# Attention operands kept whole in f32 instead of split into two f16 halves

### What is the reference?

```python
q = _rope((x @ Wq + bq).reshape(b, s, NQ, HD).transpose(0, 2, 1, 3))
k = _rope((x @ Wk + bk).reshape(b, s, NKV, HD).transpose(0, 2, 1, 3))
v = (x @ Wv + bv).reshape(b, s, NKV, HD).transpose(0, 2, 1, 3)
k, v = jnp.repeat(k, rep, axis=1), jnp.repeat(v, rep, axis=1)
scores = jnp.einsum('bhqd,bhkd->bhqk', q, k) / np.sqrt(HD)
allowed = (j <= i) & (i - j <= WINDOW)
weights = jax.nn.softmax(jnp.where(allowed, scores, -jnp.inf), axis=-1)
out = jnp.einsum('bhqk,bhkd->bhqd', weights, v)
...
for e in range(E):          # the experts, weights is zero but for a token's two
    h = jax.nn.silu(x @ w1[e]) * (x @ w3[e])
    out = out + h @ w2[e] * weights[:, e:e + 1]
```

### What was edited?

Queries (`q_s`), keys, values (`vals`, `valx`) and transposed probabilities (`pT`) become f32 tiles of the same bytes. GpSimd or VectorE writes the sum of the rotation straight into `q_s` or `keys`; the ScalarE copies and VectorE subtractions that made the halves of queries, keys and probabilities are gone. A value takes one VectorE operation instead of one on ScalarE and one on VectorE. The scores of a unit are 4 f32 matmuls of 128 columns instead of 12 in f16 (beside the mask's), the product with the values 2 f32 matmuls of 256 columns instead of 6 in f16. The shifted copy of the values goes in two DMAs instead of four, with the same bytes. The normed input, the projections, the attention output and the experts remain split.

```diff
-VAL_AT = {e: n for n, e in enumerate(e for e in ORDER if e[0] == "v")}
 ROPED = [e for e in ORDER if e[0] in "qk"]
-SPLIT = [e for e in ORDER if e[0] in ("q", "k", "ln")]
-NSPLIT = len(SPLIT)
+SPLIT = [e for e in ORDER if e[0] == "ln"]
+IN_AROT = [e for e in ORDER if e[0] in ("q", "k", "ln")]
...
-        keys = carve(NKV * 2 * KEYS).rearrange("p (g s n) -> p g s n", g=NKV, s=2)
+        keys = carve(NKV * 2 * KEYS).bitcast(f32).rearrange("p (g n) -> p g n", g=NKV)
...
         vals_flat = carve(2 * TILES * NKV * HD)
-        vals = vals_flat.rearrange("p (s t n) -> p s t n", s=2, t=TILES)
+        vals = vals_flat.bitcast(f32).rearrange("p (t n) -> p t n", t=TILES)
         valx_flat = carve(2 * TILES * NKV * HD)
-        valx = valx_flat.rearrange("p (s t n) -> p s t n", s=2, t=TILES)
+        valx = valx_flat.bitcast(f32).rearrange("p (t n) -> p t n", t=TILES)
...
-        q_s = sb("q_s", [P, 2, 2, TILES, HG, 64], f16)
+        q_s = sb("q_s", [P, 2, TILES, HG, 64], f32)
...
-        pT = sb("pT", [P, 2, 2, 512], f16)
+        pT = sb("pT", [P, 2, 512], f32)
...
+        def all_rotated(e):
+
+            upto = [o for o in ROPED if NTH[o] <= NTH[e]]
+            return sum(o in ON_POOL for o in upto), sum(o in ON_VECTOR for o in upto)
+
+        def arot_free(e):
+
+            before = IN_AROT[AROT_AT[e] - NA]
+            return (s_split_lo, SPLIT_AT[before] + 1) if before in SPLIT_AT else rotated(before)
+
+        def product(e):
+
+            return arot[:, AROT_AT[e] % NA, :]
+
+        def normed_at(e, s):
+
+            _, i, j = e
+            return hT[:, s, j, 512 * (i % 2):512 * (i % 2 + 1)]
+
+        def sum_of(e):
 
             kind, i, j = e
-            src = arot[:, SPLIT_AT[e] % NA, :]
+            parts = product(e), zrot[:, ROPED_AT[e] % NZ, :]
             if kind == "q":
-                return (q_s[:, i // 4 % 2, s, :, i % 4, :], src.rearrange("p (t q) -> p t q", q=64))
-            if kind == "k":
-                return keys[:, j, s, WINDOW + 512 * (i % 2):WINDOW + 512 * (i % 2 + 1)], src
-            return hT[:, s, j, 512 * (i % 2):512 * (i % 2 + 1)], src
+                return (q_s[:, i // 4 % 2, :, i % 4, :], *(v.rearrange("p (t q) -> p t q", q=64) for v in parts))
+            return (keys[:, j, WINDOW + 512 * (i % 2):WINDOW + 512 * (i % 2 + 1)], *parts)
+
+        def free_for_sum(e):
+
+            kind, i, j = e
+            if kind == "q":
+                return (s_mod_wide, 4) if i < 8 else (s_scored, i // 4 * 4 - 4)
+            last_use = PER_HALF * (i - 1) + HALF * j if i % 2 == 0 else PER_HALF * (i - 2) + HALF * j + 3
+            return (s_scored, last_use + 1) if i >= 2 else (s_pool_ready, POOL_READY - 1)
...
-                for s in range(2):
-                    sp.dma_start(valx[0:64, s, lo:hi, :], vals[0:64, s, lo:hi, :]
-                                 ).then_inc(s_vals_crossed[H % 2], 16)
-                    sp.dma_start(valx[64:P, s, first:hi, :], vals[64:P, s, first - 1:hi - 1, :]
-                                 ).then_inc(s_vals_crossed[H % 2], 16)
+                sp.dma_start(valx[0:64, lo:hi, :], vals[0:64, lo:hi, :]).then_inc(s_vals_crossed[H % 2], 16)
+                sp.dma_start(valx[64:P, first:hi, :], vals[64:P, first - 1:hi - 1, :]
+                             ).then_inc(s_vals_crossed[H % 2], 16)
...
-                    need = max(SPLIT_AT[("q", k + 3, 0)], SPLIT_AT[("k", h, g)])
-                    pe.wait_ge(s_split_lo, need + 1)
+                    pool_sums, vector_sums = all_rotated(max(("q", k + 3, 0), ("k", h, g), key=NTH.get))
+                    pe.wait_ge(s_rotated_pool, pool_sums)
+                    if vector_sums:
+                        pe.wait_ge(s_rotated, vector_sums)
                 bank = score[k % 2]
                 mm(bank[:, :], ident_b[:, :], masks[:, 1 if t == 0 else 0, :], start=True, stop=False)
                 for blk in range(2):
                     for hp in range(2):
                         cols = bank[:, (2 * blk + hp) * P:(2 * blk + hp + 1) * P]
 
-                        def kk(s):
-                            if blk:
-                                at = WINDOW + t * P
-                                return keys[:, g, s, at:at + P]
-                            v = keys[:, g, s, 0:P]
-                            return bass.AP(v.tensor, v.offset + WINDOW + t * P,
-                                           [list(v.ap[0]), [-WINDOW, 2], [1, WINDOW]])
-
-                        def qq(s):
-                            return q_s[:, k // 4 % 2, s, 2 * (t % HALF) + blk, 2 * hp:2 * hp + 2, :].rearrange(
-                                "p h q -> p (h q)")
-                        mm(cols, qq(0), kk(0), start=False, stop=False)
-                        mm(cols, qq(0), kk(1), start=False, stop=False)
-                        last = mm(cols, qq(1), kk(0), start=False, stop=(blk == 1 and hp == 1))
+                        if blk:
+                            kk = keys[:, g, WINDOW + t * P:WINDOW + (t + 1) * P]
+                        else:
+                            v = keys[:, g, 0:P]
+                            kk = bass.AP(v.tensor, v.offset + WINDOW + t * P,
+                                         [list(v.ap[0]), [-WINDOW, 2], [1, WINDOW]])
+                        qq = q_s[:, k // 4 % 2, 2 * (t % HALF) + blk, 2 * hp:2 * hp + 2, :].rearrange("p h q -> p (h q)")
+                        last = mm(cols, qq, kk, start=False, stop=(blk == 1 and hp == 1))
...
-                pe.wait_ge(s_pT_lo, k + 1)
+                pe.wait_ge(s_pT_done, k + 1)
                 if k >= 1:
                     pe.wait_ge(s_att_lo, k)
                 if k % PER_HALF == 0:
-                    pe.wait_ge(s_vals_crossed[h % 2], (h // 2 + 1) * 64)
+                    pe.wait_ge(s_vals_crossed[h % 2], (h // 2 + 1) * 32)
                 o_v = o_ps[:, :].rearrange("p (h n) -> p h n", h=HG)
                 for blk in range(2):
-                    v = vals_of[blk]
-                    last = three(o_v[:, :, blk * 64:(blk + 1) * 64],
-                                 lambda s: v[:, s, t, g * HD:(g + 1) * HD],
-                                 lambda s: pT[:, k % 2, s, blk * 256:(blk + 1) * 256].rearrange(
-                                     "p (h n) -> p h n", h=HG), True, True)
+                    last = mm(o_v[:, :, blk * 64:(blk + 1) * 64], vals_of[blk][:, t, g * HD:(g + 1) * HD],
+                              pT[:, k % 2, blk * 256:(blk + 1) * 256].rearrange("p (h n) -> p h n", h=HG),
+                              start=True, stop=True)
...
-                    A(pT[:, u % 2, 0, :], t_ps[:, :], ACT.Copy, scale=P_SCALE).then_inc(s_pT_hi, 1)
+                    A(pT[:, u % 2, :], t_ps[:, :], ACT.Copy, scale=P_SCALE).then_inc(s_pT_done, 1)
...
-                    elif e[0] == "v":
-                        act.wait_ge(s_ring_filled, NTH[e] + 1)
-                        if e[1] >= 2:
-
-                            act.wait_ge(s_att_ps, PER_HALF * (e[1] - 1))
-                            if e[1] % 2 == 0 and e[2] == 3:
-                                act.wait_ge(s_att_ps, PER_HALF * (e[1] - 1) + 1)
-                        A(vals[:, 0, e[1] % 2 * HALF + e[2], :], ring[NTH[e] % 2][:, :], ACT.Copy,
-                          scale=1 / W_SCALE).then_inc(s_val_hi, 1)
...
-                        if e[0] == "ln":
-                            act.wait_ge(s_ring_freed, NTH[e] + 1)
-                        else:
-                            turned_sum, value = rotated(e)
-                            act.wait_ge(turned_sum, value)
-                        if e == ("q", 0, 0):
-                            act.wait_ge(s_mod_wide, 4)
-                        if e[0] == "q" and e[1] >= 8:
-
-                            act.wait_ge(s_scored, e[1] // 4 * 4 - 4)
-                        if e[0] == "k" and e[1] >= 2:
-
-                            last_use = (PER_HALF * (e[1] - 1) + HALF * e[2] if e[1] % 2 == 0
-                                        else PER_HALF * (e[1] - 2) + HALF * e[2] + 3)
-                            act.wait_ge(s_scored, last_use + 1)
-                        dst, src = dest(e, 0)
-                        A(dst, src, ACT.Copy).then_inc(s_split_hi, 1)
+                        act.wait_ge(s_ring_freed, NTH[e] + 1)
+                        A(normed_at(e, 0), product(e), ACT.Copy).then_inc(s_split_hi, 1)
...
-                if e in SPLIT_AT and SPLIT_AT[e] >= NA:
-                    dve.wait_ge(s_split_lo, SPLIT_AT[e] - NA + 1)
+                if AROT_AT.get(e, 0) >= NA:
+                    before, value = arot_free(e)
+                    dve.wait_ge(before, value)
                 if kind in "kq":
                     col = bias_of(e)
                     half = (i if kind == "k" else i // PER_HALF) % 2
                     dve.wait_ge(s_swapped, ROPED_AT[e] + 1)
-                    last = S_(arot[:, SPLIT_AT[e] % NA, :], bank[:, :], bias_c[:, col:col + 1],
```

(65 more changed lines are left out.)

### What does the profiler show before the change?

One profiled execution on the slowest core, in us unless ns is written; L12 is line 12 of the kernel. 1 busy time (PEld: TensorE's weight loads), 2 busy tenths in 40 slices (PEclk: granted clock), 3 DMA queues, 4 the chain that ended last, 5 costly groups with the idle time before them and its releaser, 6 DMA issues.

```text
span 770.2 us, 13835 instructions
## 1 busy us (share of the span) xinstructions
PE 585.1 (76%) x4211; PEld 394.0 (51%) x4245; DVE 550.0 (71%) x945; ACT 483.8 (63%) x1223; POOL 380.5 (49%) x336
## 2 busy tenths in 40 slices
PE   4945998899897878898777777520799999999900
PEld 3423665566674655675445565320466666666600
DVE  5687988889989999888989877998233333333346
ACT  3758899899897877898777787743133333333321
POOL 1476568776566668577587541574022222222224
PEclk9969999999999999999999998855799999999965
DMA  9710020000100000200000054653111111111163
GB/s 328 231 46 0 2 56 1 1 1 1 43 7 2 1 29 28 56 2 1 0 29 29 1 169 160 205 186 109 33 53 49 53 54 49 54 52 50 41 200 127
DMA packets 35063, 48.93 MB, mean 64 GB/s; under 512 B 5310, under 2 KB 26176, under 8 KB 34753
## 3 DMA queue, kind: packets, MB, share of 16 engines
q1 hardware_dynamic: 31600, 39.85, 16.6%
q0 software_dynamic: 3408, 8.41, 3.1%
HBM read 32.63 MB, written 12.60 MB: 59 GB/s over the span
## 4 chain that ended last, share of the span: by engine, by line
DVE 30%; PE 30%; ACT 18%; issue 11%; DMA 4%; POOL 3%; SPq 3%; POOLq 0%; ACTq 0%; DVEq 0%
ACT exps L845 10%; DVE q_s L1125 5%; PE score L514 3%; DVE neg_max L1187 3%; DVE arot L1092 3%; PE o_ps L514 3%; PE o_ps L515 2%; PE o_ps L516 2%; PE t_ps L729 2%; PE score L515 2%; PE y L514 2%; PE score L516 2%; PE y L515 2%; PE y L516 2%; POOL routed L1364 2%
## 5 line engine op out<-in xcount | busy, mean ns | idle before, releaser
L1388 POOL TENSOR_TENSOR zrot<-zrot,sin_s 128x512 f32<-128x512 f32 x80 | 112.5, 1415 | 33.1 <-ACT zrot L822 33.1
L845 ACT ACTIVATE exps<-score,neg_max 128x128 f32<-128x128 f32 x256 | 90.5, 367 | 59.5 <-DVE neg_max L1187 59.2
L1427 POOL DMA_INDIRECT results<-q_s,hT x39 | 38.4, 985 | 161.0 <-ACT q_s L930 161.0
L1374 POOL TENSOR_TENSOR arot<-arot,zrot 128x512 f32<-128x512 f32 x65 | 86.3, 1328 | 53.9 <-DVE arot L1092 52.7
L1379 POOL TENSOR_TENSOR probs<-exps,inv_sum 128x256 f32<-128x256 f32 x64 | 61.0, 953 | 85.4 <-DVE inv_sum L1220 85.3
L514 PE MATMUL ring<-hT,region 128*128 128x512 f16 x160 | 64.0, 400 | 50.1 <-DVE arot L1092 45.2
L676 PE MATMUL y<-region,att 128*128 128x256 f16 x768 | 97.2, 278 | 0.7 <-DVE att L1211 0.7
L924 ACT ACTIVATE q_s<-t_ps 128x512 f16<-128x512 f32 x39 | 23.3, 597 | 103.6 <-PE t_ps L729 103.6
L676 PEld LDWEIGHTS y<-region,att 128*128 128x128 f16 x768 | 76.5, 100 | 11.3 <-DVE att L1211 0.9
L1315 DVE SCALAR_TENSOR_TENSOR q_s<-y,q_s 128x512 f32<-128x512 f32 x39 | 27.0, 691 | 61.7 <-PE y L516 61.7
L1300 DVE TENSOR_TENSOR q_s<-t_ps,q_s 128x512 f16<-128x512 f32 x39 | 27.0, 692 | 60.7 <-ACT q_s L924 60.7
(11 more groups left out here) (206 smaller groups left out, 1728.9 us busy)
## 6 DMA issues: line engine op xcount, KB each, us to landing
hT<-routed SPq DMA_DIRECT2D x39, 128.5 KB, 2.0
region<-results SPq DMA_DIRECT2D x16, 256.0 KB, 5.8
region<-region SPq DMA_DIRECT2D x12, 256.0 KB, 4.3
stage<-in_w SPq DMA_DIRECT2D x6, 512.0 KB, 5.5
hT<-in_w SPq DMA_DIRECT2D x6, 512.0 KB, 5.3
arot<-in_w SPq DMA_DIRECT2D x6, 512.0 KB, 4.0
q_s<-in_w SPq DMA_DIRECT2D x6, 512.0 KB, 5.2
x_s<-in_x SPq DMA_DIRECT2D x4, 512.0 KB, 7.1
```

The lines of the kernel that those rows point to most:

```text
L845: last = A(exps[:, k % 2, j, :], score[k % 2][:, j * P:(j + 1) * P], ACT.Exp, bias=neg_max[:, k % 2, j:j + 1], accum_out=row_sum[:, k % 2, ...
L1374: Q.tensor_tensor(a, a, zrot[:, r % NZ, :], ALU.add).then_inc(s_rotated_pool, 1)
L1388: Q.tensor_tensor(z, z, sin_s[:, half * 512:(half + 1) * 512], ALU.mult).then_inc(s_turned, 1)
```

### What were the times without the change?

| | |
|---|---|
| time, median of 3 runs (range) | 771.56 us (770.37 to 771.95) |
| the profiled execution: its time, its span | 772.06 us, 770.2 us |
| TensorE matmuls busy | 585.1 us, 76% of the span |
| VectorE busy | 550.0 us, 71% |
| ScalarE busy | 483.8 us, 63% |
| GpSimd busy | 380.5 us, 49% |
| score matmuls, first to last start | 53.9 to 476.8 us |
| first expert matmul | 543.7 us |
| chain that ended last | VectorE 30%, TensorE 30%, ScalarE 18%, issue 11%, DMA 4%, GpSimd 3% |

### Did it help?

Change in run time: -6.0%.

The changed kernel takes 725.61 us (median of 4 runs, 723.53 to 726.98) against 771.75 us for the kernel before beside it: a ratio of 0.9402, 95% interval 0.9375 to 0.9430. The profiled execution has a span of 721.7 us, 48.5 us less than before.

What follows compares the result with a forecast made beforehand. VectorE and ScalarE bound the attention before, TensorE after: at most 0.8 us a unit, of which 0.5 us is taken, 32 us over 64 units, plus a little before the first, giving 738 us, 8 chances in 10 between 716 and 757.

Steps and rivals of the forecast that it cites:

- VectorE is the limit and drops from about 6 to 4.2 us a unit: Attention: VectorE, busy some 90%, loses the low halves of queries, keys and probabilities, nearly 2 us a unit.
- ScalarE drops by 0.9 us a unit to 4.8 us: Attention: ScalarE no longer makes the queries' high half (614 ns) and drops by about 0.9 us a unit, to about 4.8.
- f32 scores take 0.87 us instead of 0.68 us of TensorE, the attention products likewise, and a unit 5.8 us of it: Attention matmuls: 128 f32 columns cost about 0.22 us; together +0.38 us a unit, TensorE streaming from about 5.4 to 5.8 us.
- TensorE becomes the new limit: Attention: at 5.8 us of streaming a unit, TensorE allows at most 6.6 - 5.8 = 0.8 us a unit, 51 us.
- Of the 0.8 us a unit that TensorE can give, in-order waits keep 0.3 us: Attention: in-order waits between engines keep some of the 0.8 us; 0.5 us a unit, 32 us, is taken as gain.
- A little more is won before the first unit: Before the first attention unit: a little more gain beside the 32 us, no size given.
- The other side, at 785 us, if f32 weight loads are not hidden and the freed VectorE time becomes idle: Attention: about 0.6 us a unit more of TensorE on the path, some absorbed, end about 785 us; slower 0.05.

### Why was the prediction right?

The forecast was 738 us, faster; 725.6 us was measured. **The main cause is VectorE's time per unit**, one of the 64 pieces of the attention. VectorE was busy about 90% of the attention and set its pace; the change takes the subtractions that made the low halves of queries, keys and probabilities off it. Two runs show this from both sides. The changed kernel with subtractions of the same number and nearly the same length put back on VectorE as idle work, whose results no other engine waits for, took 771.3 us, the time of the kernel before (ratio 1.0002, 0.9987 to 1.0018). The kernel before with only those subtractions left out, its matmuls still three in f16, took 729.0 us, 43 of the 46 us.

*VectorE is the limit and drops from about 6 to 4.2 us a unit*: right. Busy share between 100 and 400 us times the length of a unit was 0.897 x 6.71 = 6.0 us before and is 0.711 x 5.98 = 4.25 us after. That the shorter way from projection to scores was not by itself the gain follows from the idle work: it adds no step to that way and delays other engines only through VectorE's fixed order, and yet it takes back everything. Whether the shorter way is worth something once VectorE has room, no run separates: the kernel without the subtractions has it too.

*ScalarE drops by 0.9 us a unit to 4.8 us*: roughly right; by the same product it went from 5.8 to 5.1 us. Put back on the changed kernel as idle copies, its work costs 12 us (738.1 us), so it has a lesser part in the gain; in that run ScalarE was busy 93% and TensorE 94% between 100 and 400 us.

*f32 scores take 0.87 us instead of 0.68 us of TensorE, the attention products likewise, and a unit 5.8 us of it*: right. The scores measured 0.89 us, the products 0.86 to 0.90 us where nothing held them up, and 0.969 x 5.98 = 5.8 us of TensorE time go into a unit. The Trainium skill (FP8 and Floating Point Precision, TensorE Precision Notes) says that true FP32 makes four passes through the array; the trace agrees: a unit's four f32 score matmuls take 0.89 us, 0.22 us for 128 columns, four times the 0.056 us of an f16 one.

*TensorE becomes the new limit*: right. Its share of the chain that ended last rises from 30 to 64% over the whole span, and from 9 to about 72% between 100 and 400 us.

*Of the 0.8 us a unit that TensorE can give, in-order waits keep 0.3 us*: this is the term that was mis-sized. TensorE stands idle for 0.031 x 5.98 = 0.19 us of a unit, so the unit ended at 5.98 us and not at 6.1 us. Besides, from the first scores to the last there are 63 steps and not 64, so that 423 us is 6.71 us a unit, where the sum had 6.6 us: there was more to win. Together the attention gave 46 us instead of 32 us. With VectorE relieved, the waits that TensorE had for it between 100 and 400 us fell from 42.1 to 7.0 us; with the idle work of nearly the old length on VectorE they were 28.2 us again, so most of them were queueing behind its full schedule and not a fixed cost of the handoffs.

*A little more is won before the first unit*: wrong, and small. In the profiled executions the first scores came 0.7 us later; 2.9 us were won after the last ones instead, for a reason that no run shows.

*The other side, at 785 us, if f32 weight loads are not hidden and the freed VectorE time becomes idle*: it did not come. The f32 loads last 192 ns instead of 98 ns, but the records that use them start 0.11 us apart, a quarter of the 0.43 us that a record of 512 columns took, so no cost of the loads shows. With three 16-bit matmuls in place of each f32 one (only the upper 16 bits of the operands read, the rest of the change kept) the kernel took 716.5 us, so the f32 matmuls cost 9 us in place. By columns they should cost 0.38 us a unit, 24 us. With them gone TensorE was busy 0.34 us a unit less, but 0.2 us of that became waits, most of them for VectorE.

### What carries over to other kernels?

Splitting f32 operands into halves saves TensorE about a quarter (0.68 us against 0.89 us for a unit's scores here), but pays for it with a copy and a subtraction per operand on engines that may be the ones with no time left; where the operand is produced once and used in small matmuls, as queries and probabilities are here, count the split's engine time per unit against the extra passes. When one engine is 90% busy and the next ones 85%, taking work off the first wins only down to the next limit: here VectorE gave up 1.8 us a unit and the unit became 0.73 us shorter. Idle work of the same length, put back on the engine that lost the work and waited for by nobody, tells engine time from path length, provided its operands lie in the same memories as those of the work that it replaces: with SBUF in place of PSUM the idle operation took 1115 ns instead of 680 ns between 100 and 400 us, and the kernel 783.2 us instead of 771.3 us (the operation also stood at another place in VectorE's order).

### What was not expected of the hardware?

In these runs a VectorE operation with two operands in SBUF varied greatly beside a busy GpSimd, and one that read an operand from PSUM didn't. In the run that put VectorE's work back at nearly the old length, 80 idle subtractions from SBUF took 654 to 1646 ns, and 64 scaled ones from PSUM 670 to 692 ns, at the same size (min, median, max in ns):

```profile
L1136 DVE TENSOR_TENSOR spare<-sin_s,ones_h x80: 654/663/1646, 27.3 to 456.7; 128x512 f16<-128x512 f32 x80
```

```profile
L1135 DVE SCALAR_TENSOR_TENSOR spare<-o_ps,ones_h x64: 670/681/692, 78.0 to 492.3; 128x512 f16<-128x512 f32 x64
```

It is the memory and not the kind of operation: where the scaled subtraction read SBUF as well, in another run of the changed kernel with idle work on VectorE, it took 674 to 2234 ns.

```profile
L1134 DVE SCALAR_TENSOR_TENSOR spare<-sin_s,ones_h x64: 674/866/2234, 69.6 to 500.6; 128x512 f16<-128x512 f32 x64
```

In both runs every idle operation over 700 ns overlapped a GpSimd operation on tensors, though many that overlapped one stayed short. Of the 64 that read PSUM 38 overlapped one, and all stayed short. The kernel before shows a long case in its timeline:

```profile
155.58 1.48 POOL L1388 TENSOR_TENSOR zrot<-zrot,sin_s 128x512 f32<-128x512 f32 x1 [0.20 <-ACT zrot L822]
155.84 1.76 DVE L1125 TENSOR_TENSOR region<-arot,region 128x512 f16<-128x512 f32 x1
157.01 1.18 POOL L1401 TENSOR_TENSOR x_s<-x_s,ga_bo 128x256 f32<-128x256 f32 x1
```

VectorE's subtraction, 0.68 us at its shortest, starts while GpSimd multiplies and ends 0.54 us after that product is through at 157.06 us, as if it had done most of its work only then. GpSimd's next operation, on a smaller tile, starts at 157.01 us and takes 1.18 us, longer than its mean of 0.78 us; how the two shared the time is not shown. The Trainium skill (GPSIMD Engine Reference, Specifications) says that GpSimd shares its SBUF interfaces with VectorE and that they contend when a VectorE instruction has two SBUF inputs; these durations agree with it. The subtractions that the change removed from queries and keys were of this kind, so each cost VectorE more (913 ns on the mean for queries) than its 0.66 us; and GpSimd's products of probabilities became shorter by the way, 798 ns instead of 975 ns on the mean between 100 and 400 us. With the idle work of nearly the old length they were back at 974 ns; what this shortening alone is worth, no run separates.
